# Constant sums of a mixture-of-experts tail on four column quarters, chosen through 128 rows in fp32

**Trace summary.** The page is one execution under the profiler, slowest core; times in us unless marked ns, Lnnn a source line. Parts: engine busy times, 40 slices in busy tenths (PEclk is TensorE's granted clock), DMA queues, the critical chain, the costliest instruction groups (busy, mean ns, idle before and its releaser), DMA issues.

```text
span 162.4 us, 3128 instructions
## 1 busy us (share of the span) xinstructions
PE 148.4 (91%) x1003; PEld 117.7 (72%) x1003; DVE 91.9 (57%) x252; ACT 76.7 (47%) x191; POOL 69.8 (43%) x84
## 2 busy tenths in 40 slices
PE   6699999799999999999999999967969999999950
PEld 6478787577779777787676976746638988988850
DVE  0656994989686857759883674646622333233210
ACT  3137858367565475742567534101016654565610
POOL 4281925888782232213453345226300443443351
PEclk9999999999999999999999999995699999999998
DMA  4951002948939389397293700101243451000000
GB/s 128 215 132 44 8 1 80 298 111 260 223 124 284 91 249 237 118 246 196 52 349 72 243 2 0 65 0 65 69 128 103 139 130 55 18 13 28 16 0 0
DMA packets 20675, 18.65 MB, mean 115 GB/s; under 512 B 2708, under 2 KB 18816, under 8 KB 20660
## 3 DMA queue, kind: packets, MB, share of 16 engines
q1 hardware_dynamic: 18180, 16.09, 36.0%
q0 software_dynamic: 864, 1.58, 3.0%
q10 hardware_dynamic: 1616, 0.79, 2.2%
HBM read 8.10 MB, written 10.59 MB: 115 GB/s over the span
## 4 chain that ended last, share of the span: by engine, by line
PE 79%; DMA 7%; DVE 4%; POOL 3%; issue 2%; ACT 1%; SPq 0%; ACTq 0%; POOLq 0%
PE bank_pv L1120 9%; PE bank_s L1072 6%; PE bank_s L1102 5%; PE bank_q L1284 5%; PE bank_misc L1284 5%; PE bank_s L1103 4%; PE bank_s L1104 4%; PE bank_s L1268 4%; PE bank_pv L1268 4%; PE bank_pv L1124 4%; DMA wk_sb<-in_L_xattn_W_k_dram 3%; PE bank_misc L1133 3%; DMA routed<-rows,slot 2%; PE bank_q L1228 2%; PE bank_q L1031 2%
## 5 line engine op out<-in xcount | busy, mean ns | idle before, releaser
L437 POOL TENSOR_TENSOR p_sum<-probs 128x512 f32<-128x512 f32 x16 | 20.4, 1276 | 34.1 <-ACT probs L579 32.1
L579 ACT ACTIVATE probs<-bank_s,mask_bias 128x512 f32<-128x512 f32 x32 | 21.5, 682 | 8.5 <-PE bank_s L1104 8.5
L737 DVE TENSOR_REDUCE maxima<-bank_s 128x2 f32<-128x512 f32 x32 | 20.5, 682 | 2.3 <-PE bank_s L1072 2.2
L1120 PE MATMUL bank_pv<-probs,v_sb 128*64 128x256 f32 x128 | 17.3, 392 | 0.0
L496 POOL DMA_INDIRECT out_dram<-a_place,probs x7 | 6.9, 982 | 18.9 <-DVE a_place L967 18.9
L629 ACT ACTIVATE xsT<-bank_s 128x128 f32<-128x128 f32 x15 | 4.1, 277 | 22.8 <-PE bank_s L1258 22.8
L1102 PE MATMUL bank_s<-q_hi,ctx_hi 97*128 97x512 f32 x32 | 13.7, 428 | 0.0
L729 DVE TENSOR_TENSOR q_lo<-bank_q,q_hi 96x512 fp32r<-96x512 f32 x13 | 8.9, 685 | 7.6 <-ACT q_hi L548 7.6
L1072 PEld LDWEIGHTS bank_s<-ctx_mask,q_hi 97*128 97x128 f32 x64 | 8.8, 189 | 5.7 <-issue 2.9
L1072 PE MATMUL bank_s<-ctx_mask,q_hi 97*128 97x256 f32 x64 | 12.0, 304 | 0.9 <-DVE maxima L737 0.8
L1103 PE MATMUL bank_s<-q_lo,ctx_hi 96*128 96x512 f32 x32 | 12.7, 397 | 0.0
(11 more groups left out here) (219 smaller groups left out, 342.2 us busy)
## 6 DMA issues: line engine op xcount, KB each, us to landing
routed<-pad SPq DMA_DIRECT2D x13, 642.5 KB, 7.0
w_sb<-in_L_ffn_W_dram SPq DMA_DIRECT2D x4, 768.0 KB, 6.9
rows<-routed SPq DMA_DIRECT2D x8, 128.5 KB, 2.2
w_sb<-in_L_ffn_W_dram SPq DMA_DIRECT2D x2, 512.0 KB, 5.0
probs<-routed SPq DMA_DIRECT2D x6, 128.5 KB, 2.2
x_sb<-in_x_dram SPq DMA_DIRECT2D x2, 256.0 KB, 5.3
ctx_sb<-in_ctx_dram ACTq DMA_DIRECT2D x1, 384.0 KB, 7.8
wq_sb<-in_L_xattn_W_q_dram ACTq DMA_DIRECT2D x1, 256.0 KB, 3.2
```

The source lines that it names most:

```text
L437: pool.tensor_tensor(p_sum[:, n % 2, :], probs[:, n % 2, 0, :], probs[:, n % 2, 1, :], ALU.add)\
L579: act.activation(probs[:, n % 2, jb, :], bank_s2[i % 2][:, :], ACT.Exp, bias=mask_bias[:, b * JB + jb:b * JB + jb + 1]).then_inc(s["exp_do ...
L737: dve.tensor_reduce(maxima[:, b, 2 * hp:2 * hp + 2, ib], bank_s1[n % 2][:, :].rearrange("p (h j) -> p h j", h=2), AX.X, ALU.max)\
L1120: pe.matmul(dst[DH * k:DH * (k + 1), 0:S], v_sb[:, b % 2, jb, h * DH:(h + 1) * DH], probs[:, n % 2, jb, k * S:(k + 1) * S], start=(jb == 0 ...
```

**Old kernel.**

| | before |
|---|---|
| median of 3 runs | 163.89 us (163.4 to 164.58) |
| the profiled execution's own time | 164.15 us |
| its span in the profile | 162.4 us |
| PE (TensorE matmul) busy | 148.4 us, 91% of the span |
| DVE (VectorE) busy | 91.9 us, 57% |
| ACT (ScalarE) busy | 76.7 us, 47% |
| POOL (GpSimd) busy | 69.8 us, 43% |

**Computes.**

```python
x = x + tanh(g_xattn) * attention(layernorm(x), ctx, mask)     # 8 heads of 64
xn = layernorm(x)
indices = argmax(softmax(xn @ Wr + br))
for i in range(E):
    xi = xn * (indices == i)[..., None]
    h = relu(xi @ W1[i] + b1[i])
    out = out + (h @ W2[i] + b2[i])
return x + tanh(g_ffn) * out
```

**Patch.** The 32 products and the one with b2 are now issued as one run, after the last projection and ahead of turn_block. Product n writes rows 32 * (n % 4) to 32 * (n % 4) + 7 of the bank, so it uses the array's column quarter n % 4, and four partial sums arise. The product with b2 comes first: its weights (first_cols, ones in 8 of 128 columns) set all 128 rows. c_x is one fp32 copy of 128 rows, and sel has a one in each quarter, so that the choice adds the four partial sums; this product is fp32 instead of fp32r, and the split into two parts is gone. Ahead of tile 0 stand 14 products whose results nobody reads.

```diff
--- before.py
+++ after.py
@@ -51,11 +51,12 @@
     G = NB // 4
     PAIRS = B * HP
     WARM_UP = 7
+    KEEP_WARM = 14
     W_EXPERTS = 3
     PAD_TILES = 5
     LEAD = 5
     FB = F + FC
-    EE = 32 + E
+    COLS = P // 4
     SCALE = DH ** -0.5
 
     with ExitStack() as stack:
@@ -173,8 +174,9 @@
         tile_w1 = sb("tile_w1", [P, TILES], I32)
         tile_w2 = sb("tile_w2", [P, TILES], I32)
         e_of_p = sb("e_of_p", [P, 1])
-        sel = sb("sel", [EE, TILES], F32R)
-        c_x = sb("c_x", [EE, D], F32R)
+        sel = sb("sel", [P, TILES])
+        c_x = sb("c_x", [P, D])
+        first_cols = sb("first_cols", [E, P])
         b1_rows = sb("b1_rows", [E * FC, P])
         others = sb("others", [P, E * FC, E])
         b2_rows = sb("b2_rows", [E, D])
@@ -421,12 +423,13 @@
                 then_wait(select(upto[:, :, :], ALU.is_ge, 0.0, 0, [[1, E], [-1, E]], 0))
                 then_wait(pool.iota(tile_n[:, :, :], pattern=[[1, TILES], [0, E]], base=0, channel_multiplier=0, **small))
                 then_wait(pool.iota(tile_p[:, :], pattern=[[P, TILES]], base=0, channel_multiplier=0, **small))
-                then_wait(pool.iota(e_of_p[0:32, :], pattern=[[0, 1]], base=0, channel_multiplier=1, **small))
-                then_wait(pool.iota(e_of_p[32:64, :], pattern=[[0, 1]], base=0, channel_multiplier=1, **small))
+                for at in range(0, P, COLS):
+                    then_wait(pool.iota(e_of_p[at:at + COLS, :], pattern=[[0, 1]], base=0, channel_multiplier=1, **small))
+                then_wait(pool.memset(first_cols[:, :], 0.0))
+                then_wait(pool.memset(first_cols[:, 0:E], 1.0))
                 then_wait(pool.memset(others[:, :, :], 1.0))
                 then_wait(select(others[:, :, :].rearrange("p (e c) n -> p e c n", c=FC), ALU.not_equal, 0.0, 0,
                                  [[1, E], [0, FC], [-1, E]], 0))
-                then_wait(pool.memset(c_x[:, :].bitcast(F32), 0.0))
                 consts.append(made[0])
 
             def add_key_blocks(n):
@@ -672,12 +675,6 @@
                 dve.tensor_scalar(var_eps[:, a:a + n], moments[:, a:a + n, 1], EPS, None, ALU.add)\
                    .then_inc(s["var_ready"], 1)
 
-            def split(hi, lo, src):
-
-                then_wait(dve.tensor_copy(hi, src))
-                return dve.tensor_tensor(lo, src, hi, ALU.subtract)
-
-
             dve.wait_ge(ld_x[0], 16)
             moments_of(lambda k: x_sb[:, k, :], 0, 4)
 
@@ -833,7 +830,7 @@
                                                    op0=ALU.mult, op1=ALU.add))
                 dve.tensor_scalar(tile_row[:, :], tile_q[:, :], float(ROWS - P), None, ALU.min)\
                    .then_inc(s["tile_rows_ready"], 1)
-                dve.tensor_scalar(sel[:, :], tile_e[0:EE, :], E - 1.0, e_of_p[0:EE, 0:1], ALU.min, ALU.is_equal)\
+                dve.tensor_scalar(sel[:, :], tile_e[:, :], E - 1.0, e_of_p[:, 0:1], ALU.min, ALU.is_equal)\
                    .then_inc(s["tile_sel_ready"], 1)
 
             def experts_biases():
@@ -974,7 +971,7 @@
                     take_w1(k + 2)
                 if k == -1:
                     dve.wait_ge(s["c_ready"], 1)
-                    split(c_x[0:E, :], c_x[32:EE, :], bank_q[0:E, 0:D]).then_inc(s["c_kept"], 1)
+                    dve.tensor_copy(c_x[:, :], bank_q[:, 0:D]).then_inc(s["c_kept"], 1)
                 if k >= 0:
                     finish(k)
 
@@ -1222,33 +1219,34 @@
 
             attend(PAIRS - 1)
 
-            def others_add(n0, n1):
-
-                for n in range(n0, n1):
-                    pe.matmul(bank_q[0:E, 0:D], others[:, n, :], w2_sb[:, n * D:(n + 1) * D], start=(n == 0), stop=False)
+            def others_sums():
+
+
+                pe.wait_ge(s["others_ready"], 1)
+                pe.wait_ge(s["ld_w2"], 16 * w_loads)
+                pe.wait_ge(s["ld_b2"], 16)
+                pe.matmul(bank_q[:, 0:D], first_cols[:, :], b2_rows[:, :], start=True, stop=False)
+                for n in range(E * FC):
+                    at = n % 4 * COLS
+                    mm = pe.matmul(bank_q[at:at + E, 0:D], others[:, n, :], w2_sb[:, n * D:(n + 1) * D], start=False,
+                                   stop=(n >= E * FC - 4))
+                mm.then_inc(s["c_ready"], 1)
 
             misc(TAIL[0])
-            pe.wait_ge(s["others_ready"], 1)
-            pe.wait_ge(s["ld_w2"], 16 * w_loads)
-
-
-            parts = [E * FC * n // 16 for n in (0, 4, 6, 7, 16)]
-            others_add(parts[0], parts[1])
             pe.wait_ge(s["norm_done"], PAIRS - 1)
             for i in range(IB):
                 project_block(i, range(HP - 1))
-            others_add(parts[1], parts[2])
             pe.wait_ge(s["norm_done"], PAIRS)
             for i in range(IB):
                 project_block(i, [HP - 1]).then_inc(s["x1_made"], 1)
-            others_add(parts[2], parts[3])
+            others_sums()
             for step in (turn_block, logits_block, rank_block):
                 for i in range(IB):
                     step(i)
             misc(TAIL[1])
-            others_add(parts[3], parts[4])
-            pe.wait_ge(s["ld_b2"], 16)
-            pe.matmul(bank_q[0:E, 0:D], ones_f[:, 0:E], b2_rows[:, :], start=False, stop=True).then_inc(s["c_ready"], 1)
+            for _ in range(KEEP_WARM):
+
+                pe.matmul(bank_s2[1][:, P:2 * P], ident[:, :], ident[:, :], start=True, stop=True)
 
 
             def turn_xs(k):
@@ -1277,7 +1275,7 @@
                     pe.wait_ge(s["y_kept"], k - 1)
                 off = pe.value_load(tile_w2[0:1, k:k + 1], min_val=0, max_val=(E - 1) * F)
                 dst = y_bank(k)[:, 0:D]
-                pe.matmul(dst, sel[:, k:k + 1].broadcast_to([EE, P]), c_x[:, :], start=True, stop=False)
+                pe.matmul(dst, sel[:, k:k + 1].broadcast_to([P, P]), c_x[:, :], start=True, stop=False)
                 for c in range(FC):
                     if c == FC // 2:
                         pe.wait_ge(s["h_kept"], 2 * k + 2)
```

**Effect.** Run time went down by 2.7%.

| | before | after |
|---|---|---|
| median of 10 runs each | 163.49 us (161.84 to 164.58) | 158.69 us (158.24 to 160.99) |
| ratio after / before | | 0.9725, 95% interval 0.9683 to 0.9766 |
| span of the profiled execution | 162.4 us | 156.7 us |

The kernel became faster by 2.3 to 3.2%. Some executions of one kernel are slower at a lower granted clock, and the ratios here compare the fast ones alone, so they differ a little from the quotient of the medians. The two spans differ by 5.7 us, more than the medians (4.8 us), because the profiled execution of before was one of its longer ones (164.15 us), and that of after took 158.51 us.

A forecast was written before the change was run, and what follows sets the result against it. The prediction took TensorE (PE) to set the end; its terms, -2.0 + 0.8 + 0.6 - 0.4 + 0.9 = -0.1 us, led to a forecast of 163.3 us, range 161.2 to 165.3.

The forecast's parts named there:

- the choice in fp32, two records for one: In the tile loop: the fp32 choice was estimated at +0.04 us each over 15 tiles, +0.6 us.
- The early projections: Before the tile loop: without constant sums delaying them, the last projection starts at about 104.6 us, 2.0 us earlier.
- The sums in one run: Between projection and turn_block: all 32 products, estimated three times faster with quarters, take 2.8 us with b2; delay 0.8 us.
- The rival, no overlap and 167.5 us: Sums ahead of turn_block: quarters don't overlap, sums take 7.9 us, 5.9 us delay against 2.0 won; no separate chance given.
- The small steps at a higher clock: From 110 to 112 us, where the clock was 0.50: sums filling PE's gap may gain the small steps 0.4 us.
- The clock at tile 0: Start of the tile loop: over 2 us idle, a first tile at half clock costs up to 2; even odds, +0.9 us.
- DVE's split: DVE's split of the sums goes away, making the likeliest case a little better; no size given.
- the sum of -0.1: Whole kernel: the forecast's total change in us, -2.0 + 0.8 + 0.6 - 0.4 + 0.9.

**Why the prediction was wrong.**

**The main cause of the measured outcome.** The kernel became 4.8 us faster in the medians. The larger single part is the tile loop, 2.97 us less in the traces, and its cause is the 128 rows of the choice. Before, a product over 40 rows stood in each tile between products over 128 rows. Then neither its own weight load nor that of the product behind it ran ahead: the load of the choice started 0.11 us ahead of its product after the change, and together with it before. In the fp32r of the kernel before this cost 0.33 us a tile (2.34 us, against 2.01 with 128 rows of fp32r), of which the change paid back 0.11 as its choice is fp32.

With the choice alone changed, and the sums left as they were, the tile went from 2.34 to 2.12 us and the kernel from a ratio of 1 to 0.986. With the whole change but a choice over 40 rows in the same fp32 (which leaves out two of the four partial sums), the tile took 2.51 us: 0.39 us more, 0.19 of it ahead of the choice in the chain and 0.20 behind. That ate up what the way to tile 0 gains, and the ratio was 1.002. With a choice over 96 rows the tile took 2.12 us.

The other half of the 5.7 us between the two traces, 2.6 us, lies ahead of tile 0: the last projections start 2.1 us sooner, as the sums no longer stand ahead of them at 0.24 us each.

The Trainium skill, page "TensorEngine Tiling (Array Packing)", section Key Properties, says that "Changing tiling mode (not just tile) drains the TensorE". If the product over 40 rows runs in another mode than those over 96 and 128, which no run here shows by itself, then by that rule it drains the array when it comes and when it goes. The traces agree, with 0.39 us in all at 40 rows and nothing at 96.

**The step that failed: "the choice in fp32, two records for one: +0.6".** It took the 0.25 us of the fp32r choice in the chain for its own price, and 1.09 / 4 = 0.27 us for that of an fp32 product, and so made the fp32 choice the dearer one by 0.04 us a tile (the two rows give 0.02). But the 0.25 was 0.06 for the record and 0.19 for the change of rows, as a choice in fp32r over 128 rows showed. And of the 1.09 us of the four W2 products 0.20 were not their own but came with the choice ahead of them: 0.15 with its rows and 0.05 with its type. The sum had no term for the change of rows. The term was -3.0 and not +0.6, an error of 3.6 us, with the wrong sign. The trace of before could have told: eight fp32 records of the same 128x128 shape took 2 x 0.45 = 0.90 us as up products and 1.09 as W2 products. Its ranking products told as well: behind the product over one row (102.02 us) the next one started 0.10 us later, and behind that one, over 128 rows, the next after 0.04.

**The early projections: -2.0 forecast, -2.08 measured.** This step was right: the sums stood ahead of projections whose input was ready. Most of it needs no new place, though. Where the quarter products stood in the four places of the kernel before, DVE's first step on the last batch, which waits for its projection, came 3.46 us behind the ranking, against 4.97 before and 2.89 after. So 1.5 of the 2.1 us come from short products, and 0.6 from their move.

**The sums in one run: +0.8 forecast, +0.33 measured.** The run with b2 took 2.27 us, not 2.8, since the quarters give four times and not the estimated three. The rival, no overlap and 167.5 us, fell: with 28 of the 32 products on one quarter they took 6.50 us instead of 1.93 and the kernel 163.54 us, about the time of before. The Trainium skill, page "TensorEngine Tiling (Array Packing)", says in the section Key Properties that tiles of the array operate independently. By that rule products on different quarters overlap, and both runs agree.

**The small steps at a higher clock: -0.4 forecast, -0.39 measured** from the first transposition to the scatter. The granted clock was 0.98 between 108 and 110 us, where before had 0.93. That the sizes match so well is partly luck. In the kernel before with the choice alone changed, and so with the old gap in PE's work, the clock was 1.00 up to 110 us and 0.95 from 110 to 112, and this stretch took 3.25 us, less than the 3.36 of after. With the quarter sums in the four old places it had fallen to 0.50 by 106 us, and the stretch took 3.89. The five kernels with all sums ahead of turn_block took 3.17 to 3.36. So the gap in PE's work cost time in two of the three traces that have it.

**The clock at tile 0: +0.9 forecast, 0 in the profiled execution.** The prediction gave even odds to a first tile at half clock, and this execution had the good case. The 14 idle products (their results are not read) ran almost wholly at 1.2 GHz and so lasted 6.07 us, to 117.1, which left PE idle for 0.8 us only; the clock was back at 1.00 when tile 0 came and stayed there. The mechanism I feared does exist. Without the idle products the first tile ran at 0.50, and the loop took 33.52 us instead of 31.91. In the profiled executions of the two kernels with a choice over 40 rows and in fp32r over 128, the 14 products ran at full clock in 3.37 us, PE was idle for nearly 4 us, and the first tiles were slow. In the kernel with 28 of the sums on one quarter the 14 lasted 5.00 us, PE was idle for 2.15, and the loop took 33.10 us. How often that happens in the kernel after isn't shown; its two longest runs, 160.05 and 160.99 us, have no trace.

**DVE's split, forecast as a small help: off the chain.** Before, c_x was ready at 119.96 us and first read at 123.63; after, it is written at 115.81 and first read at 120.89. Its making is hidden in both, so that the split is gone saves nothing.

The last 0.46 us, from the second-last scatter to tile 0, is mostly DMA: the landing of the last scatter took 3.20 us before and 2.78 after. The sum had no term for it, and its cause stays open. From the issue of the last scatter to that of tile 0's load passed 2.77 to 3.07 us in the five kernels with all sums ahead of turn_block, and 3.16 to 3.44 in the three with 18 of them behind the scatter. So it may belong to the change, but no run singles it out.

So with the measured sizes the sum of -0.1 would have been, with nothing for the clock at tile 0, -2.1 + 0.3 - 0.4 - 3.0 = -5.2 us; the measured difference of the medians is -4.8.

**What to carry to other kernels.**

Before pricing a small product, compare the products behind it with the same shape elsewhere: here 1.09 us against 0.90 was a cost of the neighbour, paid 15 times. A product over few rows between products over all rows can be made cheaper by padding it with zero rows, even if it then has more rows and two passes (here 0.25 + 1.09 us became 0.22 + 0.89). Only 40, 96 and 128 rows were tried. Partial products with few output columns can be spread over the four column quarters and summed by a later product that is there anyway; here that made 32 of them four times as fast.

**What the runs showed of the hardware that was not expected.**

- A product over 40 rows between fp32 products over 128 cost 0.39 us more than one over 128 rows at 2.4 GHz in fp32 (tile of 2.51 against 2.12 us), and 0.33 in fp32r (2.34 against 2.01); one over 96 rows cost nothing of the kind. With 40 rows its weight load started together with its product, after 0.17 us idle; with 96 and 128 rows of fp32 it started 0.11 us ahead.
- An fp32r product over 128 rows took 0.06 us, with 0.05 more in the fp32 products behind it, against 0.22 for an fp32 one: a tile of 2.01 us.
- The length of a filler of idle products depends on the clock: the same 14 took 6.07 us at 1.2 GHz and 3.37 at 2.4. At 1.2 GHz they filled the gap better, to within 0.8 us of tile 0, which then ran at full clock; at 2.4 GHz PE was idle behind them for 3.75 and 3.87 us, and the first tiles ran at the low clock.
